# One weight subtraction to GpSimd, an earlier x tile, edge columns in two steps, two counting groups in the last query chunk

**Profiler page.** The page is one execution under the profiler, slowest core; times in us unless marked ns, Lnnn a source line. Parts: engine busy times, 40 slices in busy tenths (PEclk is TensorE's granted clock), DMA queues, the critical chain, the costliest instruction groups (busy, mean ns, idle before and its releaser), DMA issues.

```text
span 708.3 us, 11731 instructions
## 1 busy us (share of the span) xinstructions
PE 690.4 (97%) x3794; PEld 350.6 (49%) x3794; DVE 552.8 (78%) x1043; ACT 284.6 (40%) x480; POOL 349.1 (49%) x443
## 2 busy tenths in 40 slices
PE   5999999999999999999999999999999999999996
PEld 3454454544555544566654444444444444446752
DVE  7988888887666788887897765869877778775866
ACT  5355556775454466555333334531000000007640
POOL 3777767998666878875255440011111111114227
PEclk9999999999999999999999999999999999999999
DMA  9825323573000000000000006054421122100507
GB/s 342 265 65 119 81 61 90 179 238 121 0 0 0 1 1 1 1 0 1 1 1 0 1 1 219 19 179 70 112 70 56 46 81 70 35 12 1 105 1 289
DMA packets 51748, 52.02 MB, mean 73 GB/s; under 512 B 35458, under 2 KB 36490, under 8 KB 51696
## 3 DMA queue, kind: packets, MB, share of 16 engines
q1 hardware_dynamic: 51696, 51.35, 24.5%
HBM read 37.96 MB, written 5.12 MB: 61 GB/s over the span
## 4 chain that ended last, share of the span: by engine, by line
PE 77%; DVE 11%; issue 5%; POOL 3%; ACT 2%; DVEq 1%; DMA 1%; POOLq 1%; SPq 0%; ACTq 0%
PE bank L659 17%; PE bank L909 14%; PE bank L852 12%; PE bank L785 12%; PE bank L740 11%; PE bank L963 4%; DVE counts L1528 2%; DVE mem L1398 2%; PE bank L641 2%; DVE mem L1691 2%; POOL hot_src L514 2%; PE bank L844 1%; PE bank L997 1%; DMA mem<-in_L_mix_Wk 1%; POOLq L512 1%
## 5 line engine op out<-in xcount | busy, mean ns | idle before, releaser
L659 PE MATMUL bank<-mem 128*128 128x512 f16 x960 | 222.5, 380 | 0.8 <-DMA mem<-mem 0.6
L514 POOL TENSOR_SCALAR hot_src<-iota_p,src_col 125x128 bf16<-125x128 bf16 x252 | 189.2, 766 | 14.5 <-issue 14.5
L659 PEld LDWEIGHTS bank<-mem 128*128 128x128 f16 (+1 forms) x960 | 90.1, 98 | 96.6 <-issue 2.8
L1528 DVE TENSOR_TENSOR counts<-bank,counts 128x120 f32 x328 | 92.1, 281 | 47.3 <-PE bank L641 7.6
L909 PE MATMUL bank<-mem 128*128 128x512 f16 (+2 forms) x504 | 105.5, 369 | 0.0
L740 PE MATMUL bank<-mem 128*128 128x512 f16 (+2 forms) x576 | 105.1, 339 | 0.0
L785 PE MATMUL bank<-mem 128*128 128x512 f16 x420 | 92.3, 379 | 0.0
L852 PE MATMUL bank<-mem 128*128 128x512 f16 x400 | 88.0, 379 | 0.0
L740 PEld LDWEIGHTS bank<-mem 128*128 128x128 f16 (+1 forms) x576 | 55.3, 98 | 41.2
L909 PEld LDWEIGHTS bank<-mem 128*128 128x128 f16 x504 | 48.4, 98 | 54.7 <-issue 0.3
L598 POOL TENSOR_TENSOR cols<-cols 128x1 f32<-128x1 f32 x10 | 5.5, 554 | 139.4 <-DVE cols L1885 139.4
(11 more groups left out here) (198 smaller groups left out, 880.5 us busy)
## 6 DMA issues: line engine op xcount, KB each, us to landing
mem<-in_x SPq DMA_DIRECT2D x18, 512.0 KB, 3.8
out_x<-mem SPq DMA_DIRECT2D x9, 512.0 KB
mem<-in_L_mix_Wk SPq DMA_DIRECT2D x4, 1024.0 KB, 9.7
mem<-in_L_mix_Wv SPq DMA_DIRECT2D x4, 1024.0 KB, 8.3
mem<-in_L_mix_Wq SPq DMA_DIRECT2D x4, 1024.0 KB, 5.1
mem<-in_L_gnn_W SPq DMA_DIRECT2D x4, 1024.0 KB, 7.8
mem<-in_L_mix_Wo SPq DMA_DIRECT2D x4, 1024.0 KB, 6.6
mem<-in_L_ffn_w_down SPq DMA_DIRECT2D x4, 352.0 KB, 3.1
```

The lines of the kernel that those rows point to most:

```text
L514: pool.tensor_scalar(hot_src[0:EC, i, c, :], iota_p[0:EC, :], src_col[0:EC, i, c:c + 1], None, ALU.is_equal).then_inc(S["hot_src_ready"], 1)
L659: last = pe.matmul(o[:, :], xT[:, a * K + k, bass.ds(t * P, P)], w16[i][:, k, b, :], start=(at == 0 and not seeded), stop=(at == len(parts ...
L1528: dve.tensor_tensor(window, agg[i][:, k * WC:(k + 1) * WC], window, ALU.add).then_inc(S["adj_added"], 1)
```

**Old kernel.**

- time, median of 3 runs: 711.11 us (709.97 to 711.17)
- the profiled execution's time: 710.12 us
- its span: 708.3 us
- TensorE matmuls busy: 690.4 us, 97%
- VectorE busy: 552.8 us, 78%
- GpSimd busy: 349.1 us, 49%
- ScalarE busy: 284.6 us, 40%
- VectorE's low half of a weight part half, 128x2048: 2.28 us
- GpSimd's add of 128x1024 in float32: 2,347 ns
- granted TensorE clock: 0.998 of full speed

**Task.**

```python
xn = _layernorm(x)
x = x + gnn(xn, edge_index, W, b) + mix(xn, Wq, bq, Wk, bk, Wv, bv, Wo, bo)
x = x + ffn(_layernorm(x), clip_x, clip_down, w_gate, w_up, w_down)
# gnn: relu(segment_sum((xn @ W)[src] * dinv[src] * dinv[dst], dst) + b), with self loops
# mix: q = relu(xn Wq + bq); k = relu(xn Wk + bk); v = xn Wv + bv
#      ((q k^T) / (l * DH)) v per head, 16 heads of 64, then @ Wo + bo
# ffn: silu(gate) * up, down; inputs and weights rounded to 8-bit levels
```

**Modification.** A half of the values' first weight part is now scaled in place by ScalarE and subtracted by GpSimd, ahead of GpSimd's copies of the diagonal, and VectorE's list and the semaphore counts are adapted to that. The third x tile's load is issued before those of the biases and edges, and its layernorm stands earlier in VectorE's list. Of the edge columns, the source and destination numbers are copied first, and the base row, the query bias and the flag after the first keys' low half of tile 2. The first two tiles of the second half count two groups each in place of three; the two groups left over are counted in the first two blocks of the last query chunk, and a small cross sum that lay in the one-hot buffer lies in PSUM instead.

```diff
--- before.py
+++ after.py
@@ -30,8 +30,10 @@
 WC = W * T
 WINDOWS = -(-N // W)
 G = 4
-KV_GROUPS, LATE_GROUPS, Q_GROUPS = 3, 4, (12, 8)
-GROUPS = T * KV_GROUPS + (T - 2) * LATE_GROUPS + sum(Q_GROUPS)
+KV_GROUPS, SPLIT_GROUPS, LATE_GROUPS, Q_GROUPS = 3, 2, 4, (12, 8, 2)
+BEFORE_LATE = (T - 2) * KV_GROUPS + 2 * SPLIT_GROUPS
+BEFORE_Q = BEFORE_LATE + (T - 2) * LATE_GROUPS
+GROUPS = BEFORE_Q + sum(Q_GROUPS)
 CP = GROUPS * G
 FF = 352
 FB = -(-FF // P)
@@ -180,7 +182,7 @@
 
         raw16 = [part(XIN + T * P, D, dt=BF16), hot_dst_mem[:, :]]
         raw_down = [part(XIN + T * P, D, dt=F16), hot_dst_mem[:, :].bitcast(F16)]
-        kv_cross = hot_dst_mem[:, :].bitcast(F32).rearrange("p (b q n) -> p b q n", q=2, n=DH)
+        kv_cross = kv_bank[0][:, :].rearrange("p (b q n) -> p b q n", q=2, n=DH)
         kv_sum = part(EXTRA + 2 * D, 4, 4, DH)
         hot_src = sb("hot_src", [P, 2, G, P], BF16)
         src_col = sb("src_col", [P, 2, G - 1], F32)
...
@@ -257,15 +259,19 @@
         def kv_groups(h, t, par):
 
             n, first = KV_GROUPS, (T * h + t - 2) * KV_GROUPS
-            if h == 1 and not (isinstance(t, int) and t < 2):
-                n, first = LATE_GROUPS, T * KV_GROUPS + (t - 2) * LATE_GROUPS
+            if h == 1 and isinstance(t, int) and t < 2:
+                n, first = SPLIT_GROUPS, (T - 2) * KV_GROUPS + t * SPLIT_GROUPS
+            elif h == 1:
+                n, first = LATE_GROUPS, BEFORE_LATE + (t - 2) * LATE_GROUPS
             return [(first + i, (n * par + i) % 2) for i in range(n)]
 
         def q_groups(c, q, j):
 
+            if c == 2:
+                return [(GROUPS - 2 + j, j)] if j < 2 else []
             n = Q_GROUPS[c] // 8
             extra = Q_GROUPS[c] % 8 // 4
-            first = T * KV_GROUPS + (T - 2) * LATE_GROUPS + sum(Q_GROUPS[:c]) + q * (Q_GROUPS[c] // 2)
+            first = BEFORE_Q + sum(Q_GROUPS[:c]) + q * (Q_GROUPS[c] // 2)
             at = j * n + j // 2 * extra
             return [(first + at + i, (at + i) % 2) for i in range(n + extra * (j % 2))]
 
@@ -332,7 +338,7 @@
 
             def load_w(i):
                 for c in range(2):
-                    sp.wait_ge(S["w_lo"], c + 1 if i == 2 else 2 * i - 1 + c)
+                    sp.wait_ge(S["w_lo"], c + 1 if i == 2 else 2 * i - 2 + c)
                     load_half(i, c)
 
             def load_x(t, rows=P):
@@ -360,6 +366,7 @@
             load_half(0, 1)
             load_half(1, 0)
             load_half(1, 1)
+            load_x(2)
             for b_sb, b in ((bk_b, bk), (bv_b, bv)):
                 sp.dma_start(b_sb, b.rearrange("(a n) -> a n", a=1).broadcast_to([P, D])).then_inc(S["bias_in"], 16)
             sp.dma_start(bq_rows, bq.rearrange("(k p) -> k p", p=P)).then_inc(S["bias_in"], 16)
@@ -370,7 +377,6 @@
                 sp.dma_start(e[0:EB[2][1], 2, 0:EC], ev[2 * P:C]).then_inc(S["edges_in"], 16)
             for i, factor in enumerate((clip_x, clip_down)):
                 sp.dma_start(clip[:, i:i + 1], factor.rearrange("(a n) -> a n", a=1).broadcast_to([P, 1])).then_inc(SC["clip_in"], 16)
-            load_x(2)
             load_w(2)
             load_x(3)
             for t in range(2, T):
@@ -391,7 +397,7 @@
             load_block("in22", R22, 1, 1)
             sp.wait_ge(S["x_lo"], T - 2)
             load_block("in21", R21, 1, 0)
-            sp.wait_ge(S["w_lo"], 12)
+            sp.wait_ge(S["w_lo"], 11)
             load_block("in11", R11, 0, 0)
             load_block("in12", R12, 0, 1)
 
@@ -494,17 +500,20 @@
             for i in range(5):
                 n = NP * T // 10
                 pool.memset(words[:, i * n:(i + 1) * n], 0).then_inc(S["counts_set"], 1)
+            inverse_deviation(2)
+            pool.wait_ge(S["w_hi"], 3)
+            pool.wait_ge(S["w_scaled"], 1)
+            pool.tensor_tensor(w16[1][:, 0:4, 1, :], w_raw[1][:, 0:4, :], w16[1][:, 0:4, 0, :],
+                               ALU.subtract).then_inc(S["w_lo_pool"], 1)
             pool.wait_ge(S["consts"], 3)
             pool.wait_ge(S["counts_set"], 5)
             by_node = counts[:, :].rearrange("p (n s) -> p s n", s=T)
             for t in range(T):
                 r = P if t < T - 1 else LAST
                 pool.tensor_copy(by_node[:, t, t * P:t * P + r], ident[:, 0:r]).then_inc(S["counts_diag"], 1)
-                if t == 4:
-                    inverse_deviation(2)
+            inverse_deviation(3)
             pool.tensor_copy(ident16[:, :], ident[:, :]).then_inc(S["counts_diag"], 1)
             pool.memset(kvs, 0.0).then_inc(S["counts_diag"], 1)
-            inverse_deviation(3)
 
             def one_hot_src(g, i):
 
@@ -520,7 +529,7 @@
                 pool.wait_ge(S["consts"], 3)
                 one_hot_src(g + 2, i)
 
-            pool.wait_ge(S["columns"], 2)
+            pool.wait_ge(S["columns"], 1)
             pool.wait_ge(S["consts"], 3)
             one_hot_src(0, 0)
             one_hot_src(1, 1)
@@ -542,6 +551,9 @@
                     for j in range(4):
                         for g, i in q_groups(c, q, j):
                             after_group(g, i)
+            for j in range(2):
+                for g, i in q_groups(2, 0, j):
+                    after_group(g, i)
 
             def block_sum(o, terms, signal):
 
@@ -655,7 +667,10 @@
                     if fresh_x and (a, k) in ((0, 0), (0, 4), (1, 0), (1, 4)) and b == 0:
                         pe.wait_ge(S[("xT_hi", "xT_lo")[a]], 2 * t + k // 4 + 1)
                     if fresh_w and k in (0, 4) and a == 0:
-                        pe.wait_ge(S[("w_hi", "w_lo")[b]], 2 * i + k // 4 + 1)
+                        if (i, k, b) == (1, 0, 1):
+                            pe.wait_ge(S["w_lo_pool"], 1)
+                        else:
+                            pe.wait_ge(S[("w_hi", "w_lo")[b]], 2 * i + k // 4 + 1 - (b if i else 0))
                     last = pe.matmul(o[:, :], xT[:, a * K + k, bass.ds(t * P, P)], w16[i][:, k, b, :],
                                      start=(at == 0 and not seeded), stop=(at == len(parts) - 1), skip_group_check=seeded)
                     if at == len(parts) - 1:
@@ -732,7 +747,7 @@
                     if isinstance(q, int) and (c, q, j) == (0, 0, 1):
                         pe.wait_ge(S["kv_low"], 4 * T)
                     pe.wait_ge(S["q_lo"], K * c + 4 * q + j + 1)
-                    groups = q_groups(c, q, j) if c < 2 else []
+                    groups = q_groups(c, q, j) if c < 2 or q == 0 else []
                     for k in range(K):
                         for a, b in ((0, 0), (1, 0), (0, 1)):
                             w_q = w16_q[:, bass.ds(2 * K * q + 2 * k + b, 1), j * P:(j + 1) * P]
@@ -749,7 +764,7 @@
                                 count_group(g, i)
 
             pe.wait_ge(S["kv_low"], 4 * T - 1)
-            pe.wait_ge(S["w_lo"], 12)
+            pe.wait_ge(S["w_lo"], 11)
             q_blocks(0, 0)
             q_blocks(0, 1)
             with pe.Fori(0, 2) as q:
@@ -1019,7 +1034,8 @@
             def weight_high(i, c):
                 act.wait_ge(S[f"w_in{i}_{c}"], 16)
                 if i == 2:
-                    act.wait_ge(S["w_lo"], 4)
+                    act.wait_ge(S["w_lo"], 3)
+                    act.wait_ge(S["w_lo_pool"], 1)
                 elif i >= 4:
                     act.wait_ge(S["kv_full"], 2 * T)
                 act.activation(w16[i][:, 4 * c:4 * c + 4, 0, :], w_raw[i][:, 4 * c:4 * c + 4, :], ACT.Copy,
@@ -1084,12 +1100,13 @@
             weight_high(0, 1)
             weight_high(1, 0)
             xT_high(1)
+            act.activation(w_raw[1][:, 0:4, :], w_raw[1][:, 0:4, :], ACT.Copy, scale=W_UP).then_inc(S["w_scaled"], 1)
             weight_high(1, 1)
             first_high(0)
+            half_high(2, 0, 1)
             first_seed(1, proj[0], bv_b)
             first_high(1)
             first_seed(2, proj[1], bv_b)
-            half_high(2, 0, 1)
             first_v_high(0)
             first_seed(3, proj[0], bk_b)
             first_v_high(1)
@@ -1109,7 +1126,7 @@
                 act.wait_ge(S["adj_mm"], g + 1)
                 one_hot_src(g + 2, i)
 
-            act.wait_ge(S["columns"], 2)
+            act.wait_ge(S["columns"], 1)
             act.wait_ge(S["consts"], 3)
             act.wait_ge(SC["c_step"], 1)
             one_hot_src(0, 0)
@@ -1161,9 +1178,6 @@
             def kv_crossed(b):
 
                 act.wait_ge(S["kv_cols"], 4)
-                if b == 0:
-                    act.wait_ge(S["adj_added"], CP)
-                    act.wait_ge(S["hot_dst_ready"], GROUPS + 2)
                 for head, r, other in ((0, 0, DH), (1, DH, 0)):
                     act.activation(kv_cross[r:r + DH, b], kv_sum[other:other + DH, b, head::2, :], ACT.Copy,
                                    scale=M_UP / (N * DH)).then_inc(S["kv_cols"], 1)
@@ -1180,7 +1194,7 @@
             for c, (t0, n) in enumerate(QCH):
                 for m in range(K):
                     o = proj[m % 2][:, 0:n * P]
```

(24 more changed lines are left out.)

**Forecast.** TensorE, busy 97% of the span, was taken to bound the kernel, so only its waits could be gained. The terms +0.2 - 0.9 + 0.8 summed near zero: 710.9 us, range 709.0 to 713.0.

**Effect.** New time over old: 1.0043, so close to no change.

The changed kernel takes 714.11 us (711.69 to 714.99, 8 runs) against 710.76 us of the kernel before beside it: ratio 1.0043, 95% interval 1.0034 to 1.0052. It is slower by 3.35 us. In the profiled executions the span went from 708.3 to 711.4 us.

The account below looks back on a forecast made before the run.

Parts of the forecast that it names:

- some 0.4 us earlier: Before the third tile: one weight subtraction taken off VectorE lets that tile start some 0.4 us earlier.
- the early part: Up to the matmul at 63.50 us: with the earlier third tile and moved edge step, ends 0 to 0.4 us later.
- The other side: GpSimd's subtraction, 4.7 us or more, delays diagonal copies and one-hot columns; if the first count waits 2 us, 713 us.
- The early counts: From 44.89 us to the matmul's release at 63.50, VectorE works almost without a gap; the stretch begins when counting begins.
- the moved edge steps: Between the first keys' subtraction and first count: 0.47 us and two like it, near 1.1 us together; address loads must wait.
- gain of 0.9 us: First two second-half tiles: two counting groups fewer take 4 us off VectorE, removing waits of 0.60 and 0.29 us.
- loss in the second place: Last query chunk: first added group fits a 3 us gap, the second, 2.1 us, meets 0.86; 0.4 to 1.2 us returns.
- four smaller waits: TensorE's smaller waits where the change acts, beside 0.62, 0.95 and 0.60 us; about 3.3 us in all.

Follow-up runs that it names:

- subtraction after normalise: The changed kernel with one wait more: GpSimd's subtraction starts only when the third x tile is normalised; 711.46 us, ratio 1.0016.
- GpSimd part alone: The kernel before with only ScalarE's scaling and GpSimd's subtraction put in, in its old order of work; 712.09 us, ratio 1.0023.

**Why the prediction was wrong.**

**The main cause.** The change made the kernel 3.35 us slower, 714.11 us against 710.76. It put a 4.06 us subtraction on GpSimd beside VectorE instructions that did not run at the same time, and set one of them, the normalising of the third x tile (the normalise), ahead of the first seed, the bias that ScalarE writes into a PSUM bank before TensorE may accumulate there. The normalise took 3.63 us in place of 0.81, the seed came late, TensorE stood idle for 3.19 us up to 26.51 us, and then ran 2.5 us at half its clock, 1.3 us more. Three runs show the steps. With the subtraction split into two instructions, the same work took 710.12 us beside 710.50 of the kernel before. With the seed moved ahead of the normalise, the subtraction untouched, it took 710.51 us beside the same 710.50. With the subtraction back on VectorE, the lists around it in their old order and all the rest of the change kept, it took 709.6 us beside 710.29.

**How the two engines exclude each other here.** In seven places of five runs a VectorE instruction beside a long GpSimd instruction ended a fixed time behind the end of that one:

| VectorE instruction, its usual time | held by | ends of GpSimd and VectorE, us | difference |
|---|---|---|---|
| normalise, 0.81 (changed kernel) | subtraction | 24.32, 24.88 | 0.56 |
| normalise, next tile (changed kernel) | memset | 41.74, 42.29 | 0.55 |
| normalise (seed ahead of it) | subtraction | 24.11, 24.67 | 0.56 |
| normalise (subtraction in two) | first half | 23.35, 23.90 | 0.55 |
| weight subtraction, 2.28 (subtraction after normalise) | subtraction | 26.51, 28.65 | 2.14 |
| weight subtraction (GpSimd part alone) | subtraction | 23.35, 25.50 | 2.15 |
| weight subtraction (subtraction in two) | second half | 25.88, 28.03 | 2.15 |

The "weight subtraction" here is VectorE's own, of another half of the weights. The rows of the second place, in the changed kernel:

```profile
39.71 0.29 POOL L515 CAST ident<-ident 128x128 bf16<-128x128 f32 x1
39.79 2.50 DVE L1391 TENSOR_SCALAR mem<-mem,cols 128x1024 f32<-128x1024 f32 x1
39.94 1.80 POOL L516 MEMSET mem<- 128x2048 f16 x1
```

Once the other has ended, the VectorE instruction still needs 0.55 us of its usual 0.81, or 2.14 of its usual 2.28. Instructions that read one of their inputs from PSUM (0.70 and 0.69 us beside the same subtraction) were not held. It goes the other way too: beside VectorE's weight subtraction, which took its usual 2.27 us, one of GpSimd's copies of the diagonal in the changed kernel took 2.63 us, where those around it took 0.99. The Trainium skill, page "SBUF — State Buffer", section "Who interferes with whom", has this as a lock on a pair of ports that VectorE and GpSimd share, held for a whole instruction: taken by VectorE's `tensor_scalar` in its two-port mode and, against a GpSimd instruction that reads SBUF, by VectorE instructions with two inputs in SBUF, not by one with at most one SBUF input outside that mode. The traces agree in each of the three: 3.63 us, 5.83 us, 0.70 us; that the normalise ran in that mode, no view shows directly.

**The step that failed.** The prediction took the weight subtraction off VectorE as a pure gain, with the third tile "some 0.4 us earlier", and priced GpSimd's copy of it by its own length alone. It had no term for what GpSimd's 4 us would do to VectorE, nor for the order that put the normalise ahead of the seed. In place of that gain, the wait of 3.19 us and the lost clock came: the early part, forecast to end 0 to 0.4 us later, ended 3.85 us later (67.35 against 63.50). With the GpSimd part alone put into the kernel before, in its old order, the third tile went on 1.1 us later (35.52 against 34.42) and the kernel took 712.09 us beside 710.50. The effect could be read in the kernel before, where the third tile's normalise, beside GpSimd's copies of the diagonal, is the longest of ten with a median of 0.81 us:

```profile
27.27 4.20 POOL L502 CAST counts<-ident 128x128 uint16<-128x128 f32 x5
27.35 1.22 DVE L1377 TENSOR_SCALAR mem<-mem,cols 128x1024 f32<-128x1024 f32 x1
```

**The other side.** The prediction named GpSimd as the strongest way to slower, at 713 us, but through its diagonal copies and the first one-hot columns, and with 4.7 us or more for the subtraction. The engine was right and the way was not: the subtraction took 4.06 us, and the first count group of the changed kernel had no wait for GpSimd at all (0.26 before).

**The early counts.** The prediction called the stretch from the first count to the matmul at 63.50 VectorE's, so that it moves with the first count. That was right: from the start of the first count to that matmul it is 18.61 us in both kernels (44.89 to 63.50; 48.74 to 67.35). It had the moved edge steps delay that count, and they do stand ahead of it: the wait at that matmul grew by 0.53 us. The net loss of 0 to 0.4 us held without the GpSimd part, where the matmul started at 63.59 us against 63.50.

**The two groups moved.** Two counting groups were moved from the second half's first tiles to the last query chunk. The gain of 0.9 us given for the first place was right: both waits, 0.29 and 0.60 us, are gone. The loss in the second place was given as 0.4 to 1.2 us and is a wait of 0.20 us, where the kernel before had 0.14 us of idle time. One reason is in the trace: the small cross sum that now reads PSUM took 1.39 us for its two instructions, and 2.24 us before with its term in SBUF. In the kernel before its second instruction took 1.53 us beside the first of two GpSimd adds and ended 0.55 us behind it, so the move into PSUM seems to have taken off a hold of the same kind:

```profile
334.23 2.24 DVE L1646 SCALAR_TENSOR_TENSOR mem<-mem,hot_dst 64x512 f32<-64x512 f32 x2
334.28 3.21 POOL L551 TENSOR_TENSOR mem<-mem 128x512 f32<-128x512 f32 x2
```

The prediction had no term for this, so that the small loss is in part luck. No run moved the cross sum alone.

**The sum of the waits.** The four smaller waits of the kernel before were put at 1.1 us (3.3 in all); its trace has 0.26, 0.57, 0.29 and 0.46 us, 3.75 in all. Nothing hangs on this.

**The late biases.** With the third tile's load ahead of them, VectorE waited 0.98 us for the biases. In the changed kernel this cost nothing by the trace, since the normalise behind was held until 24.32 in any case. In the run with the subtraction after the normalise the 1.24 us of it stood ahead of a seed that was 1.04 us late. No run took the biases' delay away alone, so its price is not shown.

**What to carry to other kernels.**

Work moved from VectorE to GpSimd relieves VectorE only as far as VectorE's next instructions can run beside it. Here those with an input in PSUM could. The normalise and the weight subtraction, which work from SBUF alone, could not run beside GpSimd's subtraction: count such an instruction as going on only when GpSimd's ends. The pairing matters: beside GpSimd's memsets early in both kernels the weight subtraction took its usual 2.28 us, while the normalise was held by one. If the work must overlap, try it in shorter GpSimd instructions, and keep what the bottleneck engine waits for ahead of the instruction that can be held. A single instruction well above the median of its line, on an engine drawn as busy, is the sign to look for.

**What was not expected of the hardware.**

- The exclusion works in both directions: with the subtraction in two, VectorE's normalise got in between the halves, and the second half then took 2.58 us where the first took 2.13. It did not get in every time: the next tile's normalise in the changed kernel, at 39.79, began beside a short GpSimd copy that ended at 40.00, and was held until the memset that followed ended at 41.74.
- A GpSimd memset, which reads nothing, held a VectorE `tensor_scalar` too: 2.50 us for that normalise beside a 1.80 us memset, and 2.07 us for a 0.36 us step on the edges.
- One wait of 3.19 us was followed by 2.5 us at a granted clock of 0.50; after waits of 1.93, 1.50 and 1.21 us in the profiled runs of other variants it stayed at 1.00.
